# Sparse graph layer with residual norm: selection matrices built with the lists, larger norm groups, x scaled on ScalarE, and a bounds check on the gathers of the load

## The diff under test

All selection matrices of the load are built with the lists of their batch, in one place for each (56 of them, no ring); those of the end are built in one go before the endings, into tile buffers that are free by then. The starts and steps of a batch are read one search later, and VectorE no longer makes diagonals. The endings use groups of four pairs, x is scaled by the root of the degree on ScalarE (nine pairs of tiles during the load), and the residual becomes one add for a pair. The gathers of the load pass a bounds check, so that lanes whose index lies past the table's rows are left out; the ring is zeroed at the start, and such lanes get a row number that matches none. The gathers of the end have no bounds check. The order of gathers and of tiles is the same.

```diff
+END_GROUPS = ((0, 1, 2, 3), (4, 5, 6, 7), (14, 15), (8, 9, 10, 11), (12,), (13,))
-    spread = sb("spread", [P, S_RING, P])
+    spread = sb("spread", [P, S_EARLY, P])
...
+            def scale_x(m):
+                act.wait_ge(root_ok, m + 1)
+                for t in (2 * m, 2 * m + 1):
+                    nc.scalar.activation(x_all[:, t, :], x_all[:, t, :], ACT.Copy,
+                                         scale=root[:, t:t + 1]).then_inc(xs_ok, 1)
...
+                if t % 2 == 0 and 0 <= t // 2 - 3 < X_EARLY:
+                    scale_x(t // 2 - 3)
...
+            for m in range(X_EARLY, PAIRS - 1):
+                scale_x(m)
             act.wait_ge(find_ok, TILES)
...
+            nc.gpsimd.memset(ring[:, :, :], 0.0).then_inc(ring_ok, 1)
-            def gather(R, s):
+            def gather(R, s, skip=True):
...
+                if skip:
+                    nc.gpsimd.indirect_dma_start(rows, None, tables[s], index,
+                                                 bounds_check=WIDTHS[s] - 1, oob_is_err=False).then_inc(landed, 16)
+                else:
+                    nc.gpsimd.indirect_dma_start(rows, None, tables[s], index).then_inc(landed, 16)
...
             for n, (R, s) in enumerate(LATE):
-                gather(R, s)
+                gather(R, s, skip=False)
...
-                nc.vector.tensor_copy(lane_row[:, cells_of(j)], lane_cols[:, :, K + 2])
...
+                then(nc.vector.tensor_tensor(kk[:, :], lane_idx[:, cells_of(j)],
+                                             widths[:, :, :].rearrange("p b s -> p (b s)"), ALU.is_ge))
+                nc.vector.scalar_tensor_tensor(lane_row[:, cells_of(j)], kk[:, :], float(2 * P), lane_cols[:, :, K + 2],
+                                               ALU.mult, ALU.add).then_inc(lane_ok, 1)
...
-                    if t % BATCH == 0 and 0 <= j < BATCHES and s == 0:
+                    if t % BATCH == 0 and 0 <= j < BATCHES and s == 1:
                         starts_of(j)
                         reach_of(j)
-                    if t % BATCH == 0 and 0 <= j < BATCHES and s == 1:
+                    if t % BATCH == 0 and 0 <= j < BATCHES and s == 2:
                         steps_of(j)
-                    if t % BATCH == 1 and 0 <= j < BATCHES and s == 1:
+                    if t % BATCH == 1 and 0 <= j < BATCHES and s == 2:
                         lanes_of(j)
-                for _ in visits_of(t - 1):
-                    build(stage)
-                    stage += 1
+                if 1 <= t % BATCH <= 2 and j >= 0:
+                    for R in range(j * BATCH + 2 * (t % BATCH) - 2, j * BATCH + 2 * (t % BATCH)):
+                        if n_built < S_EARLY:
+                            build(R)
...
+            for k in end_stages:
+                build(stage_segs[k][0])
             lanes_of(BATCHES - 1)
...
-                for v in range(2):
-                    R = ENDS[2 * k + v]
-                    i = nc.vector.scalar_tensor_tensor(z_pair(k, v, 1), x_all[:, R, :], root[:, R:R + 1],
-                                                       z_pair(k, v, 1), ALU.mult, ALU.add)
-                then(i)
+                R = ENDS[2 * k]
+                dve.wait_ge(xs_ok, R + 2)
+                then(nc.vector.tensor_tensor(zk, x_all[:, R:R + 2, :].rearrange("p t n -> p (t n)"), zk, ALU.add))
```

More of the change, by code:

```diff
@@ L29 @@
 RING = 24
-S_RING = 20
 DIAGS = 12
@@ L35 @@
 U_AHEAD = 2
-S_AHEAD = 12
-FULL_AT = 16
+X_EARLY = 9
+END_GROUPS = ((0, 1, 2, 3), (4, 5, 6, 7), (14, 15), (8, 9, 10, 11), (12,), (13,))
 def make_plan():
@@ L59, in make_plan @@
     rest = [R for R in range(TILES) if R not in full]
-    ends = rest[:FULL_AT] + full + rest[FULL_AT:]
+    ends = [2 * m + v for ms in END_GROUPS for m in ms for v in range(2)]
     lasts = {R: (*todo[R // 2 * 2], NS - 1) for R in ends}
@@ L93, in sparse_path @@
     place = {g: n for n, g in enumerate(ringed)}
-    built = [(R, s) for R, segs in stage_segs for s in segs]
+    LAST_ROWS = range(TILES - BATCH, TILES)
+    end_stages = [N_EARLY + n for n, R in enumerate(ENDS) if R not in LAST_ROWS]
+    last_stages = [N_EARLY + n for n, R in enumerate(ENDS) if R in LAST_ROWS]
+    built = sorted((R, s) for R, segs in stage_segs[:N_EARLY] for s in segs)
+    S_EARLY = len(built)
+    built += [(stage_segs[k][0], s) for k in [*end_stages, *last_stages] for s in stage_segs[k][1]]
     built_at = {g: n for n, g in enumerate(built)}
@@ L156, in sparse_path @@
     w_ld = [sem(f"w_ld{k}") for k in range(2)]
-    bias_ld, zero_st = sem("bias_ld"), sem("zero_st")
+    bias_ld, zero_st, ring_ok = sem("bias_ld"), sem("zero_st"), sem("ring_ok")
     row_st = [sem(f"row_st{t}") for t in range(TILES // 2)]
@@ L160, in sparse_path @@
     sum_ok, find_ok = sem("sum_ok"), sem("find_ok")
-    parts_ok, two_ok, end_diag = sem("parts_ok"), sem("two_ok"), sem("end_diag")
+    parts_ok, two_ok = sem("parts_ok"), sem("two_ok")
     deg_ok, pow_ok = sem("deg_ok"), sem("pow_ok")
-    xT_ps, xT_ok, h_ps, g_ok = sem("xT_ps"), sem("xT_ok"), sem("h_ps"), sem("g_ok")
+    xT_ps, xT_ok, h_ps, g_ok, xs_ok = sem("xT_ps"), sem("xT_ok"), sem("h_ps"), sem("g_ok"), sem("xs_ok")
     count_ok, start_ps, pay_ok, steps_ps = sem("count_ok"), sem("start_ps"), sem("pay_ok"), sem("steps_ps")
@@ L174, in sparse_path, with spread_of @@
     PAIRS = TILES // 2
-    GROUPS_END = [(2 * q, 2 * q + 1) for q in range(TILES // 4 - 1)] + [(TILES // 2 - 2,), (TILES // 2 - 1,)]
+    GROUPS_END = []
+    for ms in END_GROUPS:
+        GROUPS_END.append(tuple(range(sum(map(len, GROUPS_END)), sum(map(len, GROUPS_END)) + len(ms))))
     group_of = {k: q for q, ks in enumerate(GROUPS_END) for k in ks}
+    def spread_of(n):
+        if n < S_EARLY:
+            return spread[:, n, :]
+        b, first = ((TILES - 3) % RAW, n - S_EARLY) if n - S_EARLY < TILES else ((TILES - 2) % RAW, n - S_EARLY - TILES)
+        return raw[:, b, first * P:(first + 1) * P]
     def y_pair(k):
@@ L346, in _ @@
                 sums_out(k)
+                if k == 1:
+                    for n in firsts[EARLY_DIAGS:]:
+                        if stage_segs[n][0] in LAST_ROWS:
+                            make_diag(n)
+                    scale_x(PAIRS - 1)
                 if rooted < len(GROUPS_END) and GROUPS_END[rooted][-1] <= k - 1:
@@ L418, in add_rows @@
                 if k in first_no:
[L419 to L422, removed]
+                    pe.wait_ge(diag_ok, first_no[k] + 1)
                     nc.tensor.matmul(y_ps_of(k), diag[:, first_no[k] % DIAGS, :], bias_rows[:, :],
@@ L428, in add_rows @@
                     pe.wait_ge(landed, value)
-                    i = nc.tensor.matmul(y_ps_of(k), spread[:, built_at[R, s] % S_RING, :], rows,
+                    i = nc.tensor.matmul(y_ps_of(k), spread_of(built_at[R, s]), rows,
                                          start=False, stop=s == segs[-1], skip_group_check=True)
@@ L450, in _ @@
                     stage += 1
-            pe.wait_ge(bad_ok, 1)
-            nc.tensor.matmul(list_bank[:, 0:1], ones[:, :], marks[:, 2:3], start=True, stop=True).then_inc(bad_ps, 1)
             while stage < len(stage_segs):
@@ L455, in _ @@
                 stage += 1
+                if stage == N_EARLY + 4:
+                    pe.wait_ge(bad_ok, 1)
+                    nc.tensor.matmul(list_bank[:, 0:1], ones[:, :], marks[:, 2:3], start=True, stop=True).then_inc(bad_ps, 1)
         @block.gpsimd
@@ L496, in gather @@
                     pool.wait_ge(zero_st, 16 * NS)
+                    pool.wait_ge(ring_ok, 1)
                 pairs = (STARTS[s] + WIDTHS[s] + P) // (2 * P)
@@ L503, in gather @@
                     pool.wait_ge(y_ps, stage_of[ringed[place[R, s] - RING]] + 1)
-                nc.gpsimd.indirect_dma_start(
-                    rows, None, tables[s],
-                    bass.IndirectOffsetOnAxis(ap=lane_idx[:, R * NS + s:R * NS + s + 1], axis=0)).then_inc(landed, 16)
+                index = bass.IndirectOffsetOnAxis(ap=lane_idx[:, R * NS + s:R * NS + s + 1], axis=0)
+                if skip:
[3 more added lines that the diff above has]
+                    nc.gpsimd.indirect_dma_start(rows, None, tables[s], index).then_inc(landed, 16)
             def degrees(m):
@@ L602, in lanes_of, with build @@
                 with nc.allow_low_precision("whole numbers up to 1408"):
-                    nc.vector.tensor_reduce(lane_idx[:, cells_of(j)], mask[:, :, :], AX.X, ALU.add).then_inc(lane_ok, 1)
+                    then(nc.vector.tensor_reduce(lane_idx[:, cells_of(j)], mask[:, :, :], AX.X, ALU.add))
+                then(nc.vector.tensor_tensor(kk[:, :], lane_idx[:, cells_of(j)],
+                                             widths[:, :, :].rearrange("p b s -> p (b s)"), ALU.is_ge))
+                nc.vector.scalar_tensor_tensor(lane_row[:, cells_of(j)], kk[:, :], float(2 * P), lane_cols[:, :, K + 2],
+                                               ALU.mult, ALU.add).then_inc(lane_ok, 1)
             n_built = 0
```

(28 more changed lines are left out.)

## What the kernel has to compute

```python
# x [4096, 256] f32, adj [4096, 4096] of 0 and 1, each entry 1 with chance 0.000488281
A = adj + eye(4096)
deg = A.sum(axis=1)
dinv = where(deg > 0, rsqrt(deg), 0)
A = A * dinv[:, None] * dinv[None, :]
h = concatenate([x[:2048] @ weightr, x[2048:] @ weightd])
out = leaky_relu(A @ h + bias, 0.01)
return layernorm(x + out, axis=-1, eps=1e-5)      # no gain, no shift
```

## Where the time went without the edit

| what | value |
|---|---|
| median of the runs | 293.67 us |
| the profiled execution, its span | 293.74 us, 292.2 us |
| busy over the span | VectorE 246.3, ScalarE 190.2, TensorE 172.5, GpSimd 120.9 us |
| stretch 100 to 190 us (load) | VectorE 81.64, ScalarE 70.60, TensorE 64.63, GpSimd 39.57 us; 406 GB/s |
| stretch 230 to 260 us (end) | VectorE 28.34, ScalarE 13.05, TensorE 22.59, GpSimd 22.98 us; 96 to 174 GB/s in the page's slices |
| search L565, x96 | 150.7 us busy, 1582 ns each |
| indirect gather L504, x96 | 95.1 us busy, 990 ns each |
| build of a selection matrix L614, x96 | 21.4 us busy, 291 ns each |

### Its profile

How to read it: one execution, slowest core, us unless ns; L and a number is a source line. 1 busy time by engine, 2 the same in 40 slices (tenths; PEclk the granted TensorE clock), 3 DMA queues, 4 the chain that set the end, 5 groups by cost and what they waited for, 6 DMA issues and landing times.

```text
span 292.2 us, 3101 instructions
## 1 busy us (share of the span) xinstructions
PE 172.5 (59%) x722; PEld 133.1 (46%) x722; DVE 246.3 (84%) x571; ACT 190.2 (65%) x251; POOL 120.9 (41%) x166
## 2 busy tenths in 40 slices
PE   1415426246063998609607995969697867677400
PEld 0314314234053887408505874858475544456300
DVE  0798499979979989996997999799966999997970
ACT  2556877768677878976986568789842444345450
POOL 6001101101153730610424785757878777776000
PEclk9987575675575899557966997979999999997955
DMA  6999999999999999999999999998533365656231
GB/s 227 399 420 419 412 417 420 408 421 418 399 424 409 405 404 415 415 391 425 419 365 411 408 404 401 410 397 341 153 90 107 94 174 167 179 172 176 88 108 41
DMA packets 32331, 93.18 MB, mean 319 GB/s; under 512 B 4019, under 2 KB 16950, under 8 KB 32310
## 3 DMA queue, kind: packets, MB, share of 16 engines
q1 hardware_dynamic: 23094, 76.16, 65.2%
q0 software_dynamic: 4608, 12.59, 14.1%
q10 hardware_dynamic: 4608, 4.20, 4.2%
HBM read 84.54 MB, written 8.39 MB: 318 GB/s over the span
## 4 chain that ended last, share of the span: by engine, by line
DMA 46%; issue 14%; DVE 13%; ACT 8%; POOL 7%; PE 6%; SPq 2%; ACTq 1%; POOLq 0%
DMA s_raw<-in_adj_dram 35%; DMA s_ring<-rows,s_lane_idx 11%; DVE s_found L565 7%; ACT s_junk L305 6%; POOL s_ring L504 6%; PE s_bank L429 3%; PE s_bank L381 3%; SPq L238 2%; DVE s_raw L674 1%; DVE s_raw L671 1%; ACTq L278 1%; ACT s_acc L272 1%; PE s_bank L417 1%; DVE s_stats L678 1%; ACT s_raw L335 1%
## 5 line engine op out<-in xcount | busy, mean ns | idle before, releaser
L565 DVE FIND_INDEX8 s_found<-s_ones,s_raw 128x8 uint32<-128x1416 f32 (+1 forms) x96 | 150.7, 1582 | 0.0
L305 ACT ACTIVATE s_junk<-s_raw 128x4120 bf16<-128x4120 f32 x31 | 112.8, 3638 | 39.9 <-DMA s_raw<-in_adj_dram 39.8
L504 POOL DMA_INDIRECT s_ring<-rows,s_lane_idx x96 | 95.1, 990 | 31.0 <-issue 22.2
L381 PE MATMUL s_bank<-s_weights,s_x_cols 128*128 128x256 f32 x128 | 50.5, 563 | 65.9 <-ACT s_x_cols L265 44.4
L381 PEld LDWEIGHTS s_bank<-s_weights,s_x_cols 128*128 128x128 f32 x128 | 35.1, 286 | 75.7 <-issue 63.9
L429 PE MATMUL s_bank<-s_ring,s_spread 128*128 128x256 f32 x192 | 61.4, 408 | 13.8 <-DMA s_ring<-rows,s_lane_idx 13.4
L417 PE MATMUL s_bank<-s_acc,s_ident 128*128 128x256 f32 x160 | 51.6, 406 | 6.0 <-ACT s_acc L321 6.0
L512 POOL TENSOR_SCALAR s_deg<-s_sums 128x2 f32<-128x2 f32 x15 | 4.3, 290 | 114.0 <-ACT s_junk L305 114.0
L429 PEld LDWEIGHTS s_bank<-s_ring,s_spread 128*128 128x128 f32 x192 | 35.3, 198 | 30.1 <-issue 14.6
L417 PEld LDWEIGHTS s_bank<-s_acc,s_ident 128*128 128x128 f32 x160 | 31.4, 203 | 10.6 <-ACT s_acc L321 6.5
L335 ACT ACTIVATE s_raw<-s_raw,s_stats 128x256 f32<-128x256 f32 x32 | 16.7, 589 | 13.4 <-DVE s_stats L697 13.4
(11 more groups left out here) (73 smaller groups left out, 137.6 us busy)
## 6 DMA issues: line engine op xcount, KB each, us to landing
s_raw<-in_adj_dram SPq DMA_DIRECT2D x64, 704.0 KB, 11.8
s_raw<-in_adj_dram SPq DMA_DIRECT2D x32, 640.0 KB, 9.6
s_x_all<-in_x_dram SPq DMA_DIRECT2D x8, 512.0 KB, 11.1
rows<-s_acc ACTq DMA_DIRECT2D x32, 128.0 KB, 7.1
out_dram<-s_raw SPq DMA_DIRECT2D x16, 256.0 KB, 2.3
s_ring<-rows,s_lane_idx POOLq DMA_INDIRECT x96, 4.7
s_weights<-in_L_gnn_weightr_dram SPq DMA_DIRECT2D x1, 256.0 KB, 8.4
s_weights<-in_L_gnn_weightd_dram SPq DMA_DIRECT2D x1, 256.0 KB, 14.3
```

What stands on the lines that cost most here:

```text
L305: nc.scalar.activation(junk[:, :], raw[:, t % RAW, :], ACT.Abs, accum_out=sums[:, t:t + 1]).then_inc(sum_ok, 1)
L381: i = nc.tensor.matmul(h_banks[m % 2][:, v * C:(v + 1) * C], x_cols[:, m % 2, v * KC + k, :], weights[:, side, k, :], start=(k == 0), stop ...
L504: nc.gpsimd.indirect_dma_start(rows, None, tables[s], bass.IndirectOffsetOnAxis(ap=lane_idx[:, R * NS + s:R * NS + s + 1], axis=0)).then_i ...
L565: return nc.vector.max_index(found[:, t // BATCH % 2, t % BATCH, s, :], ones[:, 0:K], seg_cols(t, s, K))
```

## Forecast, written ahead of the run

The prediction took the adjacency load to be bound by full DMA engines, with VectorE close behind. From 293.7 us it took 4 us for skipped lanes and 2.5 us for the end, giving 287.2 us, range 281 to 293.5.

## Timing with the edit

Run time went down by 0.6%.

The changed kernel took 291.39 us (median of 20 runs, 290.21 to 293.38) against 293.83 us of the kernel before in the same runs: a ratio of 0.994, 95% interval 0.9917 to 0.9962. It is faster by about 2.4 us, where 6.5 us had been forecast. The profiled execution took 292.43 us, with a span of 290.9 us.

What follows compares the result with a forecast made beforehand.

Steps and rivals of the forecast that it cites:

- the DMA engines are full: Adjacency load: DMA engines full and VectorE resting only 14.8 us in seven waits for starts; shorter waits just stop VectorE holding back.
- what shortens the load is the skipping; I count 4 us: Early gathers in the load: a third of 128 lanes empty, skipping them saves at most 8 us, 6 by bytes, 4 counted.
- VectorE keeps up, some 2.5 us saved at the end: After the last gather: earlier builds, x scaled elsewhere and fewer shifts let VectorE keep up, ending near 282.5 us.
- The way to a slower kernel: Gathers on GpSimd: a bounds check costing 0.3 us each piles up 6 us, about 297 us; slower by over 1% given 0.13.

## Afterwards

### Why the prediction was wrong

The prediction forecast 287.2 us: 4 us from the gathers that skip empty lanes, with VectorE's shorter waits only making room for that, and 2.5 us from the endings. The kernel came to 291.39 us from 293.83 us. The direction was right for another reason than the one given: neither of the two terms came in, and the gain came from the part that had been given none of it.

**The main cause of the gain: the starts are read one search later.** The starts are the result of a small matmul that says where each row's edges begin in a list; VectorE waits for them at the head of each batch, and steps and lanes, read after them, moved with them. Put alone into the kernel before, this took it from 293.28 to 290.75 us (ratio 0.9934, 0.9909 to 0.9958), as much as the whole change. Put back to the old place in the changed kernel, with no lanes skipped in either, it cost 4.0 us: 294.83 against 290.82 us.

The step that failed here is the premise "the DMA engines are full", by which shorter waits were worth nothing of their own. In the kernel before, the load moves 398 to 424 GB/s in stretches of 6 us from 20 to 200 us, but only 380 and 384 GB/s between 146 and 158 us, where the DMA share reads 1.04 and 1.02; with the starts read later alone it is 405 and 403 GB/s there, at 1.02 and 1.04. The share adds up the times of packet records, and these grow: between 146 and 158 us, 32 of the 731 data packets of the adjacency and the gathers took over 300 ns (up to 1046), where the medians are 215, 196 and 161 ns for the three sizes; with the starts read later alone none of 778 did (up to 253 ns).

The mechanism, as far as the traces show it: the queue that issues the load waits for VectorE's searches to free a tile buffer, 119.8 us in 27 waits between 20 and 200 us.

```profile
SPq L236 <- DVE s_found L565: 119.8, 27, 7.8
```

With one search more ahead of the question, and the steps and lanes behind the last search of their tiles, less work stands between the answer and the freed buffer. For the batch whose starts came at about 135 us the wait itself was longer with the starts read later alone (4.16 against 2.69 us), and yet the buffer of the batch's second tile came free at 143.48 instead of 145.22 us, and its next load was issued at 143.56 instead of 145.29 us. How much of the gain is the search ahead of the wait, and how much the steps and lanes behind the searches, was not separated.

Not all of this gain is placed. With the starts put back, the profiles show the loss in the load: tile 30, the last but one of 32, has landed and is summed by ScalarE 3.4 us later (202.66 against 199.28 us). With the starts read later alone, they show 1.1 us of 3.1 us in the load; most of the rest lies behind the last gather, where TensorE's granted clock was at 0.50 (1.2 GHz) from 266 to 268 us in the kernel before, after TensorE had waited 1.7 us for a gather, and at 1.00 (2.4 GHz) in the other. Whether the unprofiled runs of the two differ there is not known; their granted clocks over the whole execution do not (means of 0.818 and 0.813).

**The step "what shortens the load is the skipping; I count 4 us".** This is the term that failed. The skip cut the gathers' queue from 12.59 to 10.19 MB and from 41.2 to 34.0 us of engine time, as estimated; but the sums of tile 30 began at 200.08 us instead of 200.40 us, and without the skip the changed kernel took 290.82 us, no longer than the 291.39 us with it. The prediction divided the saved work by 16 engines, while the lists fill the lanes from the bottom, so that the empty lanes are the top ones of every gather. The packet records of the trace show that the saving comes in whole packets: of the 32 data packets of a gather, four rows each, 565 of the 1,792 in the load became empty, 2,464 of all 3,072 stayed whole, and only 43 lie between. And the load shows that half of the engines' parts came no sooner: of the 16 raises of the semaphore for the first segment of tile 30, eight came 3.7 us ahead of the other eight. With the list positions dealt evenly over the lanes, and the same 10.19 MB, that gap was 0.6 us, tile 30 was summed at 195.94 us and the kernel took 287.64 us (ratio 0.9812); with the same dealing and no skip it took 290.41 us. So a skip that is spread is worth 2.8 us, less than the 4 us counted, and the one that was made nothing that shows. That the eight late parts belong to the engines with the low lanes is inferred: the records carry no engine numbers.

The Trainium skill, "DMA: Bandwidth & Descriptors", section "The descriptor swizzle", says that in one transfer of 1 MiB to 128 partitions each DMA engine writes a fixed set of eight partitions, engines 0 to 7 those up to 63 and engines 8 to 15 the rest. If a gather is split the same way, a list of some 84 lanes leaves engines 0 to 7 as loaded as before; the eight early and eight late raises fit this. The same page, section "Why a DMA increments its semaphore by 16 and not by 1", says that the engines of one DMA finish independently and that only the full count means that all has landed; the trace agrees: tile 30 came no earlier (0.3 us), though half of its raises did and the engines as a whole had 7.2 us less to do.

**The step "VectorE keeps up, some 2.5 us saved at the end".** Its terms, 7.4 us after a copy at 275.1 us, give the forecast 282.5 us as the end of the last normalisation; the 284.2 us beside it is where that instruction starts, and it ends at 285.3 us, so the step as reckoned would have saved 2.8 us. VectorE did not keep up. The copies of the last four pairs out of PSUM began between 267.1 and 273.2 us, 2 us apart; VectorE needs 2.5 us a pair and 1.0 us for a shift (the small steps from the root to the factors of a group), so it began the last pair 3.3 us after its copy had begun (3.5 us before). From there to the end of the last normalisation it is 7.4 us, against 6.7 us before: the big group leaves ScalarE ten normalising instructions (5.0 us) in a row, and the last root waits 1.6 us behind them. From the last gather to the end of the last normalisation the profile shows 16.1 us, against 16.8 us. Even these 0.7 us can't be credited to the new endings: three other executions with the same endings (no skip, lanes dealt evenly, both) show 15.2, 16.4 and 14.3 us, and the kernel before with only the starts read later has the old endings and shows 14.9 us. With groups of two pairs the changed kernel took 291.29 us, the same as with groups of four. What the builds in one place, the scaling on ScalarE and the new endings do one by one was not separated; together, without the later starts and without the skip, they left the kernel at 294.83 us, 0.7% above the kernel before.

**The way to a slower kernel** was a bounds check that costs GpSimd 0.3 us a gather. It costs 0.05 us: the median of a gather before 205 us went from 957 to 1007 ns.

### What to carry to other kernels

Work taken off a DMA queue shortened the load here only once it was spread over the lanes: before counting the mean over the engines, ask which partitions the removed rows belong to, and deal the rows evenly if they are all on one side. Where an engine that frees load buffers waits for an answer, put independent work ahead of the question, and work that the buffer does not need behind the release; doing so with one search and a few small steps was here worth as much as the whole change. To find such places look for dips in GB/s, not for gaps in the DMA share.

### What the runs showed of the hardware that was not expected

- The share of busy DMA time can stay at 0.99 to 1.04 while the rate falls from about 410 GB/s to between 345 and 384. The packets' own times grow there: up to 1.9 us where the median is about 0.2 us (74 to 80 us, with the starts read as before and no skip).
- A skipped row does not vanish from the trace: the queue has 4608 packets with the skip and without it. A packet of four skipped rows carries 16 bytes and takes 11 ns, one of four rows 4096 bytes and 210 ns on average; 565 are of the first kind.
- The same 10.19 MB in the same number of gathers took 291.39 or 287.64 us, by nothing but which lane a row goes to.
